# Two expert layers: both choices of a token kept in rows of their own and added by identity products

**Profiler page.** The page is one execution under the profiler, slowest core; times in us unless marked ns, Lnnn a source line. Parts: engine busy times, 40 slices in busy tenths (PEclk is TensorE's granted clock), DMA queues, the critical chain, the costliest instruction groups (busy, mean ns, idle before and its releaser), DMA issues. The chain is left out here.

```text
span 1782.7 us, 31768 instructions
## 1 busy us (share of the span) xinstructions
PE 1596.6 (90%) x11904; PEld 1371.2 (77%) x11904; DVE 1087.8 (61%) x2044; ACT 780.5 (44%) x1410; POOL 177.2 (10%) x166
## 2 busy tenths in 40 slices
PE   6998389999999489899999999999999749999990
PEld 5786289999999389588787787878787549999990
DVE  3687567777777543156565565656565547767774
ACT  2445155555555332145454444544453324445540
POOL 1113201111111110200000000000000030011002
PEclk9998599999999789999999999999999869999995
DMA  6995366666666344241110112020112046666643
GB/s 188 366 399 200 116 224 206 210 202 201 209 212 210 110 145 151 72 126 35 31 53 23 49 27 58 18 58 22 54 25 86 11 136 211 209 203 195 218 161 90
DMA packets 92117, 246.00 MB, mean 138 GB/s; under 512 B 32758, under 2 KB 39414, under 8 KB 76790
## 3 DMA queue, kind: packets, MB, share of 16 engines
q1 hardware_dynamic: 81526, 219.87, 36.5%
q0 software_dynamic: 10496, 24.81, 5.9%
HBM read 179.14 MB, written 65.50 MB: 137 GB/s over the span
## 5 line engine op out<-in xcount | busy, mean ns | idle before, releaser
L1804 PE MATMUL banks<-a_ch,a_wm 128*128 128x362 f32 (+1 forms) x1024 | 285.5, 340 | 9.5 <-DVE a_cl L1965 9.5
L1155 DVE TENSOR_TENSOR e_lo<-e_raw,e_hi 128x2048 fp32r<-128x2048 f32 x98 | 225.3, 2299 | 87.1 <-ACT e_hi L1235 87.1
L1112 PE MATMUL banks<-e_xh,e_hi 128*128 128x256 f32 x768 | 215.9, 281 | 10.5 <-DVE e_xl L1171 10.5
L1112 PE MATMUL banks<-e_xl,e_hi 128*128 128x256 f32 x768 | 215.7, 281 | 0.0
L1112 PE MATMUL banks<-e_xh,e_lo 128*128 128x256 f32 x768 | 215.3, 280 | 0.0
L1235 ACT CAST e_hi<-e_raw 128x2048 fp32r<-128x2048 f32 x98 | 186.5, 1903 | 29.0 <-PE banks L1129 29.0
L1804 PEld LDWEIGHTS banks<-a_ch,a_wm 128*128 128x128 f32 x1024 | 186.1, 190 | 11.1 <-DVE a_cl L1965 10.6
L1804 PE MATMUL banks<-a_cl,a_wm 128*128 128x362 f32 (+1 forms) x512 | 168.8, 330 | 0.0
L1978 DVE TENSOR_REDUCE a_nmax<-banks 100x1 f32<-100x822 f32 x128 | 123.5, 1007 | 71.9 <-PE banks L1838 71.9
L1112 PEld LDWEIGHTS banks<-e_xh,e_hi 128*128 128x128 f32 x768 | 145.1, 189 | 16.9 <-issue 10.9
L1129 PE MATMUL banks<-e_hi,e_hh 128*128 128x512 f32 x384 | 153.6, 400 | 0.0
(11 more groups left out here) (268 smaller groups left out, 3036.6 us busy)
## 6 DMA issues: line engine op xcount, KB each, us to landing
e_raw<-wout SPq DMA_DIRECT2D x50, 1024.0 KB, 14.7
e_raw<-w SPq DMA_DIRECT2D x34, 1024.0 KB, 19.7
slot_rows<-a_zero SPq DMA_DIRECT2D x66, 514.0 KB, 9.8
e_raw<-wgate SPq DMA_DIRECT2D x17, 1024.0 KB
e_raw<-wup SPq DMA_DIRECT2D x17, 1024.0 KB, 5.1
a_craw<-ctxT SPq DMA_DIRECT2D x32, 361.0 KB
e_xs<-slot_rows SPq DMA_DIRECT2D x18, 514.0 KB, 3.7
p_raw<-Wkv SPq DMA_DIRECT2D x4, 1024.0 KB, 12.4
```

Of the source, the lines that this page charges most:

```text
L1112: mm = nc.tensor.matmul(ps[:, bank, 0:CAP], w[:, cc, cut], x[:, cc, :], start=t == 0, stop=t == len(terms) - 1)
L1155: nc.vector.tensor_tensor(lo[g % 2][i], raw[q % RAW][:], hi[g % 2][i].bitcast(F32), ALU.subtract)\
L1804: mm = nc.tensor.matmul(ps[:, 6 + half, 0:wide], w[:, cc, cut], x[:, cc, start:start + wide], start=cc == 0 and t == 0, stop=cc == DC - 1 ...
```

**Starting point.**

- time, median of 3: 1786.88 us (1781.91 to 1788.09)
- profiled execution: 1784.43 us, span 1782.7 us
- TensorE (PE) busy: 1596.6 us, 90% of the span; mean granted clock 0.943
- VectorE (DVE) busy: 1087.8 us, 61%
- ScalarE (ACT) busy: 780.5 us, 44%
- GpSimd (POOL) busy: 177.2 us, 10%
- DMA: 246.00 MB, mean 138 GB/s
- weight chunks read by `project` (Wkv): 4 of 1024.0 KB, median 12.4 us to landing
- f32 product of 512 columns (L1838): 529 ns a record

**Reference program.**

```python
x = x + _L0_xattn_ref(_layernorm(x), ctx_1024, ...)
xn = _layernorm(x)                              # L0 ffn, DF = 2048
h = gelu(einsum('td,efd->tef', layernorm(xn) * gamma + beta, W1) + b1)
y = einsum('tef,edf->ted', h, W2) + b2
x = x + xn + sum_over_top2(weight * y)
x = x + _L1_xattn_ref(_layernorm(x), ctx_1024, ...)
xn = _layernorm(x)                              # L1 ffn, D_FFN = 1024
h = silu(einsum('bsd,efd->ebsf', xn, w_gate)) * einsum('bsd,efd->ebsf', xn, w_up)
y = einsum('ebsf,edf->bsed', h, w_down)
x = x + layernorm(sum_over_top2(weight * y)) * ln_gamma + ln_beta
```

**Change tried.** The DRAM array of sums gets a row for each choice of each token; the stores are plain, and the second no longer waits for the first. The residual stays in SBUF. `project` and `finish` read both rows of a token and add them with two products with the identity in PSUM; `project` then adds this to the residual, reading three blocks of tokens ahead of the first four weight chunks and five behind them. The zeroing of the sums and the residual's store leave `front`, which has one copy buffer fewer (4 for 5). The bias b2 is loaded for each pass (one expert's row, broadcast) in place of one load of all experts, and only gamma and beta are waited for ahead of the first rows. The last two blocks of the second product are ordered half by half, so that the first half's rows can be scaled and stored earlier. `finish` spreads the normalisation over VectorE, ScalarE and GpSimd.

```diff
-        self.sums = [nc.dram_tensor(f"token_sums{n}", (CAP + B * T, D), F32, kind="Internal").ap() for n in range(2)]
+        self.sums = [nc.dram_tensor(f"token_parts{n}", (CAP + 2 * B * T, D), F32, kind="Internal").ap() for n in range(2)]
...
-    ZERO_ROWS = [(k.rows[0], r) for r in range(E * SPAN // CAP + 1)] + [(k.sums[0], 0)] + [(k.sums[1], r) for r in range(4)]
-    COPIES = 5
+    ZERO_ROWS = [(k.rows[0], r) for r in range(E * SPAN // CAP + 1)]
+    COPIES = 4
...
-                        sp.dma_start(k.sums[0][CAP + T * b:CAP + T * b + T, :], k.x[:, b, :]).then_inc(x_out, 16)
...
# experts, SyncE
-                    sp.dma_start(b1[:], a["b1"]).then_inc(c_in, 16)
-                    sp.dma_start(b2[:].rearrange("p e d -> p (e d)"),
-                                 a["b2"].rearrange("e d -> (e d)").partition_broadcast(128)).then_inc(c_in, 16)
+                    sp.dma_start(b1[:], a["b1"]).then_inc(b1_in, 16)
...
+                    if not gated:
+                        sp.wait_ge(y_b, j * 2 + 1)
+                        sp.dma_start(b2[:], a["b2"][bass.ds(e, 1), :].broadcast_to([128, D])).then_inc(b2_in, 16)
                     rows(j + 1)
...
# experts, GpSimd
-                        if s == 1:
-                            pool.wait_ge(y_out, j * 32 + 16)
...
-                                                in_=y[:, s, :], in_offset=None, compute_op=ALU.add).then_inc(y_out, 16)
+                                                in_=y[:, s, :], in_offset=None).then_inc(y_out, 16)
...
# experts, TensorE
+                    for s in range(2):
+                        for q in range(NB - 2, NB):
...
+                            mm = second(q, s)
+                            if s == 1:
+                                mm.then_inc(out_done, 1)
+                        if s == 0:
+                            mm.then_inc(out_half, 1)
...
# experts, VectorE (and ScalarE's wait for c_in)
-                    dve.wait_ge(c_in, 64)
+                    dve.sem_inc(y_b, 1)
+                    dve.wait_ge(c_in, 32)
...
-                    dve.wait_ge(out_done, NB * j + USED + NB)
+                    dve.wait_ge(out_half, j + 1)
...
# finish
+                for b in range(B):
+                    pe.wait_ge(z_in[b], 32)
+                    for j in range(2):
+                        mm = nc.tensor.matmul(ps[0:T, b, :], k.ident[0:T, 0:T], z[:, j, b, :], start=j == 0, stop=j == 1)
+                    mm.then_inc(added, 1)
...
+                    nc.scalar.activation(u[b % 3][:], ps[0:T, b, :], ACT.Identity, bias=nm[:, b:b + 1],
+                                         scale=rs[:, b:b + 1]).then_inc(un, 1)
...
# project, SyncE
-                for b in range(B):
-                    sp.dma_start(k.x[:, b, :], k.sums[0][CAP + T * b:CAP + T * b + T, :]).then_inc(x_in[b], 16)
+                def parts_in(b):
+                    after(sp, added, b - 2)
+                    for j in range(2):
+                        first = CAP + (j * B + b) * T
+                        sp.dma_start(parts[:, b % 3, j, :], k.sums[0][first:first + T, :]).then_inc(x_in[b], 16)
+
+                for b in range(3):
+                    parts_in(b)
                 for n in range(s1.AHEAD, CHUNKS):
+                    if n == s1.AHEAD + 4:
+                        for b in range(3, B):
+                            parts_in(b)
...
# project, TensorE
-                for b in range(5):
-                    turn(b)
+                def add_parts(b):
+                    pe.wait_ge(x_in[b], 32)
+                    if b >= 4:
+                        pe.wait_ge(summed, b - 3)
+                    for j in range(2):
+                        mm = nc.tensor.matmul(ps[0:T, b % 4, :], k.ident[0:T, 0:T], parts[:, b % 3, j, :],
+                                              start=j == 0, stop=j == 1)
+                    mm.then_inc(added, 1)
+
+                for b in range(6):
+                    add_parts(b)
+                for b in range(2):
+                    turn(b)
+                for b in range(6, B):
+                    add_parts(b)
+                for b in range(2, 5):
+                    turn(b)
+                pe.wait_ge(summed, B)
...
# project, VectorE
-                        dve.wait_ge(x_in[b], 16)
+                        dve.wait_ge(added, b + 1)
+                        nc.vector.tensor_tensor(k.x[:, b, :], k.x[:, b, :], ps[0:T, b % 4, :], ALU.add).then_inc(summed, 1)
+                        dve.wait_ge(summed, b + 1)
                         own.note(nc.vector.bn_stats(k.st[:, b, :], k.x[:, b, :]))
```

More of the change, by code:

```diff
@@ L159, in __init__ @@
         self.npass, self.gap = tile("npass", [T, E]), tile("gap", [T, E])
-        self.start, self.ids = tile("start", [T, E + 1]), tile("ids", [T, B])
+        self.start, self.ids = tile("start", [T, E + 1]), tile("ids", [T, 2, B])
         self.neg, self.second, self.den = tile("neg", [T, 1]), tile("second", [T, 1]), tile("den", [T, 1])
@@ L174, in constants @@
                   allow_small_or_imprecise_dtypes=True).then_inc(made, 1)
-        pool.iota(self.ids[:], pattern=[[T, B]], base=CAP, channel_multiplier=1,
+        pool.iota(self.ids[:], pattern=[[B * T, 2], [T, B]], base=CAP, channel_multiplier=1,
                   allow_small_or_imprecise_dtypes=True).then_inc(made, 1)
@@ L322, in front @@
         own_r, labelled, copied = k.sem("r0_dve_own"), k.sem("r0_labelled"), k.sem("r0_rows_copied")
-        raised, weighed, x_done, x_out = (k.sem(f"r0_{n}") for n in ("raised", "weighed", "x_done", "x_stored"))
+        raised, weighed, x_done = (k.sem(f"r0_{n}") for n in ("raised", "weighed", "x_done"))
         raw_in = [k.sem(f"e0_raw_in{q}") for q in range(ahead0.LOADED)]
@@ L378, in _ @@
                         sp.dma_start(dst[CAP * n:CAP * (n + 1)].rearrange("(p s) d -> p (s d)", p=128),
-                                     zero[:, 0:CAP * dst.shape[1] // 128]).then_inc(zeroed, 16)
-                sp.dma_start(k.sums[1][4 * CAP:CAP + B * T].rearrange("r (q d) -> (r q) d", q=4), zero[:, 0:D // 4])\
-                    .then_inc(zeroed, 16)
+                                     zero[:]).then_inc(zeroed, 16)
                 for n in range(E * SPAN // CAP + 1):
@@ L384, in _ @@
                         .then_inc(zeroed1, 16)
-                def x_out_of(some):
-                    for b in some:
-                        sp.wait_ge(x_done, b + 1)
-                        sp.dma_start(k.sums[0][CAP + T * b:CAP + T * b + T, :], k.x[:, b, :]).then_inc(x_out, 16)
                 for q in range(ahead0.LOADED):
@@ L396, in _ @@
                     else:
-                        x_out_of(range(4))
                         sp.wait_ge(pj, first_half(PAIRS - 1, "k") + 2)
                     sp.dma_start(ahead0.raw[q][:], a[ahead0.names[q][0]][ahead0.names[q][1]]).then_inc(raw_in[q], 16)
-                x_out_of(range(4, B))
                 for b in range(B):
@@ L463, in _ @@
                     if b == 5:
-                        pool.wait_ge(zeroed, 16 * len(ZERO_ROWS) + 16)
+                        pool.wait_ge(zeroed, 16 * len(ZERO_ROWS))
                     if b >= 5:
@@ L749, in route_weights @@
                         dve.wait_ge(scattered[b - COPIES], 32)
[L750 removed]
+                        own.note(nc.vector.tensor_copy(rows2[:, b % COPIES, D:D + 1], r.ids[:, 1, b:b + 1]))
                     r.weights(nc, dve, own, b, raised, True, rows[:, b, D + 1:W], rows2[:, b % COPIES, D + 1:W], weighed)
@@ L777, in _ @@
                 dve.wait_ge(made, 4 + r.CONSTANTS)
-                nc.vector.tensor_copy(rows[:, :, D], r.ids[:]).then_inc(labelled, 1)
-                nc.vector.tensor_copy(rows2[:, :, D], r.ids[:, 0:COPIES]).then_inc(labelled, 1)
+                nc.vector.tensor_copy(rows[:, :, D], r.ids[:, 0, :]).then_inc(labelled, 1)
+                nc.vector.tensor_copy(rows2[:, :, D], r.ids[:, 1, 0:COPIES]).then_inc(labelled, 1)
                 for b in range(B):
@@ L963, in experts @@
         dest = k.sb(c, L + "dest", [128, 2], U32)
-        b2 = None if gated else k.sb(c, L + "b2", [128, E, D])
+        b2 = None if gated else k.sb(c, L + "b2", [128, D])
         lb = k.sb(c, L + "lb", [T, D]) if gated else None
@@ L979, in experts @@
         y_b, label_v, label_a, made = (k.sem(L + n) for n in ("y_bias", "label_dve", "label_act", "dump_made"))
+        b1_in, b2_in, out_half = k.sem(L + "b1_in"), k.sem(L + "b2_in"), k.sem(L + "out_half")
         lb_in, own_v, issue = k.sem(L + "lb_in"), k.sem(L + "dve_own"), k.sem(L + "store_issue")
@@ L1061, in _ @@
                 with pool.Fori(0, n) as j:
[L1062 to L1066, removed]
-                    for s in range(2):
-                        if s == 1:
-                            pool.wait_ge(y_out, j * 32 + 16)
+                    for s in range(2):
+                        if not gated:
+                            pool.wait_ge(y_b, j * 2 + s + 2)
+                        elif s == 0:
```

(103 more changed lines are left out.)

3 lines of the change are left out of this document (1 added, 2 removed).

**Predicted.** TensorE was taken to bound the inside of the expert stages, with the change acting at the joints where it waits. Minus 6, plus 10 and minus 5 gave about minus 1.5 us: 1785 us, range 1771 to 1795.

**Outcome.** Run time went up by 0.87%.

The changed kernel took 1801.61 us (median of 4, 1798.7 to 1802.72) against 1786.18 us for the kernel before, measured beside it: 1.0087 of its time, 95% interval 1.0071 to 1.0102. The change made the kernel about 15 us slower; the range of the prediction ended at 1795.

What follows compares the result with a forecast made beforehand.

Steps and rivals of the forecast that it cites:

- the projection's start: Projection behind layer 0's experts: first product 36 us after opening, plus 17; with 7.3 gained by the stores, about 10 lost.
- The wait behind the weights: Projection: five of eight token blocks stand behind four 1,024 KB weight chunks; fourth block put at 20 us.
- the hold-up: Projection's small reads held back by weight chunks; without this the joint would gain 7 us, time near 1770.
- The joints: Stage changes where TensorE waits: about 6 us less into layer 0's experts, minus 7.3 behind them, minus 6.4 at the end.
- The last stage: Final stage, 27.0 us before: sixteen identity products take an estimated 16 us, limit shifts from VectorE to TensorE, plus 1.2.
- The strongest way to slower: TensorE keeps half clock through identity products: 27 us in last stage, some 5 more in projection, 1801 us; slower overall 0.22.
- The order of the last products: Inside the expert stages, bounded by TensorE: the changed orders and removed wait earn little; no separate size given.

**Why the prediction was wrong.**

The change stored both expert outputs of a token in rows of their own, so that the two stores of a pass need no order, and made the next stages add the rows. The forecast was no change (1785 us, range 1771 to 1795); the kernel went from 1786.18 to 1801.61 us.

**The main cause: the projection's start, mis-sized.** The projection is the stage behind layer 0's experts; it reads the rows of eight blocks (a block is the 100 tokens of one sequence), five of them behind four weight chunks of 1,024 KB. The prediction put its first product 36 us after the stage's opening, 17 us later than before: 20 us until the fourth block is read and 16 us of work behind it. The product came at 44.9 us, 25.9 us later than the 19.0 of the kernel before. Both terms were too small. The fourth block came at 23.3 us: 9.4 until its read was issued and 13.9 more until it landed. (Two other traces of the same stage had it at 21.2 and 25.7 us, and the first product at 43.6 and 47.9.) The work behind it took 21.6 us. Its first 3.8 us were a wait of VectorE for the block's two identity products, at a granted clock of 0.50; the 16 us counted additions on VectorE and no such wait.

The wait behind the weights was the right mechanism, but for less than half of the 25.9 us. With all token rows read ahead of the weights and nothing else changed, the first product came at 33.9 us and the kernel took 1786.59 us: the order of the reads made 11.0 us. The other 14.9 are the price of summing two rows a token ahead of that product. The prediction put this price at nothing where it said that without the hold-up the joint would gain 7 us and the kernel take about 1770. With the reads ahead, VectorE waited 8.2 us for identity products and made eight additions of 0.7 us. With the additions moved to VectorE as well, the product came at 31.2 us, 12.2 later than before, and sixteen additions are 11 of these, as VectorE hardly ever waited. With the additions moved and the order kept, the kernel took 1801.52 us, no less than the changed one. With one row a token read ahead of the weights and the sums left out, the product came at 20.1 us and the kernel took 1775.6.

The windows of the changed kernel (busy time of each engine in two microseconds; then granted clock, share of the DMA engines, GB/s) show what moved while the block was awaited:

```profile
614.00:616.00 2.00, 2.00 (x4) 0.75 (x3) 0.00 (x0) 0.00 (x0) 0.00 (x0) 0.50 1.05 381
616.00:618.00 2.00, 2.00 (x5) 0.62 (x3) 1.27 (x2) 0.00 (x0) 0.00 (x0) 0.80 1.05 388
618.00:620.00 2.00, 0.50 (x2) 0.00 (x0) 1.85 (x6) 0.00 (x0) 0.72 (x1) 1.00 1.04 384
620.00:622.00 2.00, 0.00 (x0) 0.00 (x0) 0.00 (x0) 0.00 (x0) 0.00 (x0) 0.55 0.90 335
622.00:624.00 2.00, 0.00 (x0) 0.00 (x0) 0.00 (x0) 0.00 (x0) 0.00 (x0) 0.50 0.67 252
624.00:626.00 2.00, 0.00 (x0) 0.00 (x0) 0.00 (x0) 0.00 (x0) 0.00 (x0) 0.50 0.65 243
```

Until 620 every DMA engine is busy, at 381 to 388 GB/s; then the rate falls to about 250 GB/s, with two thirds of the engines. The weight chunks took a median of 13.9 us to land, against 12.4 before. The last of them landed at 626.1, by its semaphore in the trace, and the fourth block 1.6 us behind it. The Trainium skill, in "DMA: Bandwidth & Descriptors", section "Why a DMA increments its semaphore by 16 and not by 1", says that a transfer of 100 partitions is spread over 10 of 16 engines, 0.625 of them; the share of 0.65 to 0.67 is near that.

**The joints, right.** The wait for the large bias load went: the first product of layer 0's experts came 6.3 us sooner after the first rows' read (6 forecast). From the last product of a layer's experts to the next stage's opening the way shrank by 8.5 and 7.7 us (7.3 and 6.4 forecast). Of the 8.5 us, 5.5 are the second store's wait for the first (they start 1.58 us apart, 7.05 before), and 2.1 the first store's earlier start behind the last product (1.1 us, 3.2 before).

**The last stage, mis-sized.** The prediction gave it 1.2 us more and named TensorE as its new limit; it took 7.8 us more (34.8 against 27.0), and the last identity product ended 12.7 us ahead of the stage's end. Half of the 7.8 us is a late start, half a longer tail. The first block's products, two of 512 columns in float32, took 3.73 us at a granted clock of 0.50, 1.2 of 2.4 GHz, so the first statistics came 7.5 us after the opening instead of 3.1. From 1778 the clock was granted in full, and VectorE set the pace again, 2.26 us a block; the last statistics came 3.9 us later than before. The tail behind them grew from 6.7 to 10.6 us, as three engines took turns on it. With the normalisation put back on VectorE alone the stage took 32.3 us; without the identity products (and the second row) it took 31.6. About 2 us of the 7.8 were separated by neither. For the sixteen products the estimate was 16 us, and they took 18.3 from the first to the last. (The 529 ns a record of the table before is a mean over records of 512 and of 310 columns; those of 512 took 637 ns.)

**The strongest way to slower: its number met by luck, its cause in part.** The prediction named 1801 us for a TensorE that stays at half clock through all identity products, some 11 us of it in the last stage and 5 in the projection. In the last stage the clock rose, and 28 of the 32 product records took 14.02 us, 0.5 us each. In the projection the clock was granted at 0.50 again after each wait for a read, and the 3.8 us ahead of the fourth block's addition are products at that clock. Later, at full clock, two blocks' products took 3.60 us there, so an estimated 2 of the 3.8 us are the clock's. The kernel that added on VectorE instead was no faster, but a second addition stood there for the products, so what the half clock cost in all stays open.

**How far the sum was off.** The forecast was 1.5 us less; the profiled spans differ by 17.8 us the other way, 19.3 in all. The projection's start makes 8.9 of them, the last stage 6.6, the first stage 2.9, the passes of layer 0's experts 2.5 and the way from the projection to layer 1's last product 1.2; the three joints gave back 2.8 more than forecast.

**The order of the last products, a small cost where little was expected.** Layer 0's passes took 2.5 us more in all, and 2.3 to 3.6 us more in the seven traces with this code. The last two blocks of the second product are now made half by half, so the last hidden block is wanted earlier by three products. TensorE's waits in those passes (total us, times, longest), which were absent before:

```profile
PE banks L1090 <- DVE e_hl L1196: 1.4, 7, 0.2
```

They are 1.4 of the 2.5 us. The bias load of each pass changed too; neither was undone alone, so the cause of the rest stays open.

**Not in the sum.** The first stage reached its end 2.9 us later in this profile. ScalarE waits there for a copy buffer, of which there is one fewer (total us, times, longest):

```profile
ACT r_rows L867 <- DMA slot_rows<-r_rows,slot: 8.1, 1, 8.1
```

The wait was 5.8 to 7.1 us in the six other traces of this front, and in the kernel before ScalarE idled 3.86 us at the same place. The last routing store of the front came between 202.75 and 207.41 in these traces and at 203.99 before, so most of the 2.9 us may be scatter; the missing buffer was not run alone, and its price stays open.

**What to carry to other kernels.**

When an accumulating store is replaced by plain stores and a later sum, the sum has to be priced where its result is first needed: here each joint gave 6 to 9 us once, and the sums stood ahead of the first product of the next stage. A small read that gates a stage belongs ahead of large loads in the same queue, even if those are wanted early too; moving it there was worth 11 us of this stage, and left 14.9 us for reading and adding two rows a token. Behind a long wait of TensorE the float32 identity products of a block came at half clock (3.7 us, against about 1.8 later), and spreading the short chain of the last stage over three engines made its tail 3.9 us longer.

**What the runs showed of the hardware.**

A tiny VectorE operation that ran beside a GpSimd addition ended only with it. In the last stage the shift of one column of 100 partitions took 0.15 us at 1778.52, with GpSimd between its operations, and 0.72 and 1.21 us beside GpSimd's addition, ending with it to 0.02 us:

```profile
1783.63 1.26 POOL L1332 TENSOR_TENSOR x_res<-x_res,f_u 100x512 f32<-100x512 f32 x1
...
1784.18 0.72 DVE L1354 SCALAR_TENSOR_TENSOR f_nm<-f_mv,f_rs 100x1 f32<-100x1 f32 x1
...
1792.65 1.26 POOL L1332 TENSOR_TENSOR x_res<-x_res,f_u 100x512 f32<-100x512 f32 x1
1792.72 1.21 DVE L1354 SCALAR_TENSOR_TENSOR f_nm<-f_mv,f_rs 100x1 f32<-100x1 f32 x1 [0.44 <-POOL f_rs L1336]
```

The first pair ends at 1784.90 and 1784.89, the second at 1793.93 and 1793.91. The Trainium skill, in "SBUF — State Buffer", section "Who interferes with whom", says that a VectorE instruction with two inputs in SBUF contends with a GpSimd instruction that reads SBUF, and that the ports they share are an exclusive lock; the trace agrees.
